# A mixture-of-experts kernel: tables that put the first 16 batches' rows first, 17 batches summed beside the last tiles, and a longer fill behind each return

**Profiler page.** How to read it: one execution, slowest core, us unless ns; L and a number is a source line. 1 busy time by engine, 2 the same in 40 slices (tenths; PEclk the granted TensorE clock), 3 DMA queues, 4 the chain that set the end, 5 groups by cost and what they waited for, 6 DMA issues and landing times.

```text
span 366.5 us, 14080 instructions
## 1 busy us (share of the span) xinstructions
PE 339.8 (93%) x3585; PEld 288.0 (79%) x3586; DVE 308.6 (84%) x1042; ACT 291.3 (79%) x851; POOL 251.4 (69%) x415
## 2 busy tenths in 40 slices
PE   7899999999999999999998999999999999999950
PEld 4467777777777787768775689999999999999940
DVE  6778999999999999999989978788666666667887
ACT  4899999999999999999997776666566666666671
POOL 6631487787768777777774457888888766576650
PEclk9999999999999999999999999999999999999995
DMA  4122033213322311030000121222222222228917
GB/s 96 46 85 81 2 105 105 79 46 110 98 62 67 105 48 48 25 107 25 26 32 17 38 76 60 63 83 74 89 84 81 66 72 73 66 72 248 283 38 229
DMA packets 42601, 29.39 MB, mean 80 GB/s; under 512 B 5459, under 2 KB 39327, under 8 KB 42544
## 3 DMA queue, kind: packets, MB, share of 16 engines
q1 hardware_dynamic: 35792, 18.99, 19.2%
q0 software_dynamic: 4320, 8.53, 6.6%
q10 hardware_dynamic: 2432, 1.18, 1.1%
HBM read 17.53 MB, written 11.62 MB: 80 GB/s over the span
## 4 chain that ended last, share of the span: by engine, by line
PE 72%; DVE 16%; issue 6%; ACT 3%; POOL 1%; DVEq 1%; ACTq 0%; POOLq 0%
PE ps_s L755 16%; PE ps_s L766 15%; PE ps_t L646 11%; PE ps_o L657 6%; PE ps_s L630 5%; PE ps_s L620 4%; DVE mx L1339 3%; PE ps_t L748 2%; PE ps_x L677 2%; PE ps_x L716 2%; PE ps_o L727 2%; DVE sums L1356 1%; PE ps_o L671 1%; DVE x L1616 1%; PE ps_o L733 1%
## 5 line engine op out<-in xcount | busy, mean ns | idle before, releaser
L582 POOL DMA_INDIRECT results<-eo,didx x71 | 69.6, 981 | 29.4 <-DVE didx L1686 15.9
L457 POOL DMA_INDIRECT lists<-rows,slots x64 | 66.8, 1044 | 18.6 <-issue 14.2
L755 PE MATMUL ps_s<-xtT,w1c 128*128 128x128 f32 x568 | 75.3, 276 | 0.1
L766 PE MATMUL ps_s<-w2s,hT 128*128 x568 | 75.1, 275 | 0.0
L1074 ACT ACTIVATE pT<-ps_t 77x512 f32<-77x512 f32 x128 | 74.0, 595 | 0.9 <-PE ps_t L646 0.9
L646 PE MATMUL ps_t<-identf,pr 128*77 128x128 f32 x512 | 72.7, 275 | 0.4 <-ACT pT L1074 0.3
L755 PEld LDWEIGHTS ps_s<-xtT,w1c 128*128 128x128 f32 x568 | 69.1, 192 | 0.4 <-DVE xtT L1705 0.3
L766 PEld LDWEIGHTS ps_s<-w2s,hT 128*128 128x128 f32 x568 | 69.0, 192 | 0.3 <-issue 0.3
L1172 ACT ACTIVATE w1c<-w1s 128x512 f32 x71 | 44.7, 630 | 25.1 <-PE ps_s L755 22.6
L646 PEld LDWEIGHTS ps_t<-identf,pr 128*77 128x77 f32 x512 | 58.5, 147 | 6.9 <-issue 4.6
L1176 ACT ACTIVATE hT<-h 128x512 f32<-128x512 f32 x71 | 44.7, 629 | 22.0 <-DVE h L1723 20.0
(11 more groups left out here) (217 smaller groups left out, 609.6 us busy)
## 6 DMA issues: line engine op xcount, KB each, us to landing
xt<-lists SPq DMA_DIRECT2D x71, 66.0 KB
ys<-results SPq DMA_DIRECT2D x15, 256.0 KB, 3.7
xin<-in_x_dram SPq DMA_DIRECT2D x16, 128.0 KB
w1s<-in_L_ffn_W_dram SPq DMA_DIRECT2D x8, 256.0 KB
w2s<-in_L_ffn_W_dram SPq DMA_DIRECT2D x8, 256.0 KB
out_dram<-x SPq DMA_DIRECT2D x5, 256.0 KB, 4.6
cin<-in_ctx_dram SPq DMA_DIRECT2D x16, 77.0 KB
results<-eo,didx POOLq DMA_INDIRECT x71
```

The source lines that it names most:

```text
L457: nc.gpsimd.indirect_dma_start(lists, bass.IndirectOffsetOnAxis(ap=slots[:, r, s * TOPK + k:s * TOPK + k + 1], axis=0), rows[:, r, s, k, : ...
L582: nc.gpsimd.indirect_dma_start(results, bass.IndirectOffsetOnAxis(ap=didx[:, r:r + 1], axis=0), eo[:, r, :], None, bounds_check=TOPK * NTO ...
L755: last = nc.tensor.matmul(ps_s[:, r, c * P:(c + 1) * P], w1c[:, r, c * P:(c + 1) * P], xtT[:, r, :], start=True, stop=True)
L766: last = nc.tensor.matmul(ps_s[:, 2 + r, 0:D], hT[:, r, c * P:(c + 1) * P], w2s[:, bass.ds(e + c * D, D)], start=(c == 0), stop=(c == FC - 1))
```

**Timings so far.**

| what | value |
|---|---|
| time, median of 3 (range) | 367.69 us (367.22 to 368.12) |
| the profiled execution: own time, span | 368.32 us, 366.5 us |
| busy: PE, DVE, ACT, POOL | 93%, 84%, 79%, 69% |
| 340 to 350 us: PE, DVE, ACT, POOL busy | 10.00, 8.93, 5.95, 6.42 us |
| 350 to 358 us: PE, DVE, ACT, POOL busy; DMA share | 2.82, 6.95, 6.95, 4.30 us; 0.15 |
| 358 to 366 us: PE, DVE, ACT, POOL busy; DMA share | 0.00, 5.91, 1.12, 0.00 us; 0.90 |

**Task.**

```python
x = x + xattn(layernorm(x), ctx, ctx, ...)          # 16 heads, mask over the 77 keys
y = layernorm(x)
gate = l2norm(y @ Wp.T) @ l2norm(sim).T / temperature
top_v, top_i = top_k(gate, 2);  p = softmax(top_v)
h  = gelu(y @ W1[e] + b1[e])                        # 128 -> 512
eo = h @ W2[e] + b2[e]                              # 512 -> 128
x = x + p[0] * eo[top_i[0]] + p[1] * eo[top_i[1]]
```

**Modification.** A third count is taken, of the rows of the first 16 batches (`HALF`). The first table now holds first the full tiles that these rows fill or begin, of each expert, then the others of the first 24 batches; the second table takes what is left of the 16 first, then of the 24, of the 28 and of all. So the results of the first 16 batches are complete after 49 tiles, and SyncE loads chunks 0 to 3 from there and chunks 4 and 5 after 55 tiles. VectorE sums 17 batches beside the last 17 tiles, then the three left of chunk 4 by itself; ScalarE helps with chunk 5 alone. The fill behind a return has 480 columns instead of 240, and stands behind all returns but the last (before: none behind the last five but 120 columns behind the last but one).

```diff
+    HALF = NB // 2
+    HALF_DONE = FULL_TILES + NE
-    PARTS = 3
+    PARTS = (2, 4)
-    HEADS = (4, 6)
+    HEADS = (5, 6)
-    EARLY = 11
+    EARLY = 17
-        pace = sb("pace", [P, 6, 416])
+        pace = sb("pace", [P, 6, 480])
-        SUMMED = (0, 1, 2, 3, 6, 4, 5, 7)
+        SUMMED = (0, 1, 2, 3, 4, 6, 5, 7)
...
-            late = PART_DONE + FRING + 1
+            late, later = HALF_DONE + FRING + 1, PART_DONE + FRING + 1
             steps(sp, load_tile, early, late - 1, early, late - 1, FRING)
-            all_returned(sp, PART_DONE)
-            for j in range(late, max(N_TILES, late + PART // CH)):
-                if j < N_TILES:
-                    load_tile(j, j)
-                if j < late + PART // CH:
+            all_returned(sp, HALF_DONE)
+            for j in range(late, N_TILES):
+                if j == later:
+                    all_returned(sp, PART_DONE)
+                load_tile(j, j)
+                if j - late < HALF // CH:
                     load_results(sp, j - late)
+                elif 0 <= j - later < (PART - HALF) // CH:
+                    load_results(sp, HALF // CH + j - later)
             store(sp, 0)
             all_returned(sp, MOST_DONE)
             load_results(sp, PART // CH)
             for c in range(1, EARLY // CH):
                 store(sp, c)
             late_results(sp, 0)
-            for c in (EARLY // CH, 3, 6):
+            for c in (4, 6):
                 store(sp, c)
...
             def give_back(j, m):
                 r = m % FRING
                 after_tile(pool, FE["didx_ready"], j)
+                after(pool, FE["paced"], j - 2, N_TILES - 1)
                 after_tile(pool, FE["eo_ready"], j)
-                after(pool, FE["paced"], j - 2, N_TILES - 5)
                 settled(pool)
...
-                if not known(j) or j < N_TILES - 5:
-                    nc.gpsimd.memset(pace[:, m % 2, 0:240], 0.0).then_inc(FE["paced"], 1)
-                elif j == N_TILES - 2:
-                    nc.gpsimd.memset(pace[:, m % 2, 0:120], 0.0).then_inc(FE["paced"], 1)
+                if has(j, 1, N_TILES):
+                    nc.gpsimd.memset(pace[:, m % 2, 0:480], 0.0).then_inc(FE["paced"], 1)
...
-                if known(J - 0) and J - 0 == PART // 2 + 3:
-                    after_b(pe, E["subA"], 2 * (J - 0) - 1)
-                    count_rows(PART // 2 - 1, ps_s[:, 0, 512 - NE:512])
+                if J in (HALF // 2 + 3, PART // 2 + 3):
+                    after_b(pe, E["subA"], 2 * J - 1)
+                    count_rows(J - 4, ps_s[:, 0, 512 - NE:512])
...
-            act.wait_ge(p_step, 3)
-            scaled(3, 0)
-            scaled(3, 1)
             act.wait_ge(E["diff_ready"], NP)
             nc.scalar.activation(expd[:, PART:NB], diff[:, PART:NB], ACT.Exp).then_inc(exp_ready, 1)
-            scaled(4, 0)
-            scaled(4, 1)
+            act.wait_ge(p_step, 3)
+            scaled(5, 0)
+            scaled(5, 1)
             late_results(act, 1)
-            after_y(act, 5)
-            scaled(5, 1)
-            for c in (4, 5):
-                store(act, c)
+            store(act, 5)
             store(act, NB // CH - 1, CH // 2, CH)
...
                 elif part == 0 and stage == 2:
-                    written(nc.vector.tensor_copy(edges[:, 0:2, :], tiles_i[:, 1, :, :]))
+                    written(nc.vector.tensor_tensor(tiles0[:, 0, :], half_tiles[:, :], tiles_i[:, 1, 0, :], ALU.min),
+                            nc.vector.tensor_copy(tiles0[:, 1, :], tiles_i[:, 1, 0, :]),
+                            nc.vector.tensor_copy(edges[:, 2, :], tiles_i[:, 1, 1, :]),
+                            nc.vector.tensor_tensor(todo[:, 0:NE], half_tiles[:, :], tiles_i[:, 1, 0, :], ALU.min))
                 elif part == 0 and stage == 3:
-                    written(nc.vector.tensor_tensor_scan(cum[:, 0:W], ones16[:, 0:W], now, 0.0, ALU.mult, ALU.add))
+                    written(nc.vector.tensor_tensor(todo[:, NE:W], tiles0[:, 1, :], tiles0[:, 0, :], ALU.subtract))
+                elif part == 0 and stage == 4:
+                    written(nc.vector.tensor_tensor_scan(cum[:, 0:W], ones16[:, 0:W], todo[:, 0:W], 0.0, ALU.mult, ALU.add))
...
+            def half_table(stage):
+                if stage == 0:
+                    dve.wait_ge(cnt_copied, 1)
+                    written(nc.vector.tensor_scalar(tiles_i[:, 0, 0, :], cnt[:, 0, :], float(P - 1), None, ALU.add))
+                    return
+                dve.wait_ge(tab_step, tab_steps[0])
+                if stage == 1:
+                    written(nc.vector.tensor_scalar(tiles_i[:, 1, 0, :], tiles_i[:, 0, 0, :], P.bit_length() - 1, None,
+                                                    ALU.arith_shift_right))
+                else:
+                    written(nc.vector.tensor_copy(half_tiles[:, :], tiles_i[:, 1, 0, :]))
...
             second_sum(EARLY - 1)
-            first_sum(EARLY)
-            second_sum(EARLY)
-            dve.wait_ge(weighted, 1)
-            wide_sum(3, 0)
-            dve.wait_ge(weighted, 2)
-            wide_sum(3, 1)
+            for b in range(EARLY, 5 * CH):
+                first_sum(b)
+                second_sum(b)
             for stage in range(3):
                 chances(1, stage)
             dve.wait_ge(p_step, 6)
-            for c in SUMMED[4:]:
+            for c in SUMMED[5:]:
                 after_y(dve, c)
-                if c == 4:
-                    dve.wait_ge(weighted, 3)
+                if c == 5:
+                    dve.wait_ge(weighted, 1)
                     wide_sum(c, 0)
-                    dve.wait_ge(weighted, 4)
-                    wide_sum(c, 1)
-                elif c == 5:
-                    for b in range(c * CH, (c + 1) * CH):
-                        first_sum(b)
-                    dve.wait_ge(weighted, 5)
+                    dve.wait_ge(weighted, 2)
                     wide_sum(c, 1)
                 else:
                     for b in range(c * CH, (c + 1) * CH):
```

More of the change, by code:

```diff
@@ L49, in xattn_moe_kernel @@
     PART_DONE = (PART * S * TOPK + NE * (P - 1)) // P
+    HALF = NB // 2
+    HALF_DONE = FULL_TILES + NE
     MOST = NB - 4
     MOST_DONE = (MOST * S * TOPK + NE * (P - 1)) // P
+    assert HALF * S * TOPK + NE * (P - 1) < FULL_TILES * P
     PART_TILES = [FULL_TILES, N_TILES - FULL_TILES]
@@ L92, in xattn_moe_kernel @@
         neghalf = sb("neghalf", [P, 1])
-        iota_e = sb("iota_e", [P, PARTS * NE])
-        list_base = sb("list_base", [P, PARTS, NE])
+        iota_e = sb("iota_e", [P, PARTS[1] * NE])
+        list_base = sb("list_base", [P, PARTS[1], NE])
         iota_p = sb("iota_p", [P, 1])
@@ L171, in xattn_moe_kernel @@
         slots = sb("slots", [P, RING, 2 * TOPK], i32)
-        cnt = sb("cnt", [P, 2, NE])
-        cnt0 = sb("cnt0", [P, NE])
+        cnt = sb("cnt", [P, 4, NE])
+        tiles0 = sb("tiles0", [P, 2, NE])
+        half_tiles = sb("half_tiles", [P, NE])
         tiles_i = sb("tiles_i", [P, 2, 2, NE], i32)
[L176 to L180, removed]
+        edges = sb("edges", [P, 1 + PARTS[1], NE])
+        todo = sb("todo", [P, PARTS[1] * NE])
+        cum = sb("cum", [P, PARTS[1] * NE])
+        ones16 = sb("ones16", [P, PARTS[1] * NE])
         upto = sb("upto", [P, NE])
-        ahead = sb("ahead", [P, PARTS * NE])
-        starts = sb("starts", [P, 3, PARTS, NE])
-        cmp = sb("cmp", [P, PARTS * NE])
+        ahead = sb("ahead", [P, PARTS[1] * NE])
+        starts = sb("starts", [P, 3, PARTS[1], NE])
+        cmp = sb("cmp", [P, PARTS[1] * NE])
         which = sb("which", [P, 1])
-        oh_t = sb("oh_t", [P, PARTS * NE])
-        start_oh = sb("start_oh", [P, 3, PARTS * NE])
+        oh_t = sb("oh_t", [P, PARTS[1] * NE])
+        start_oh = sb("start_oh", [P, 3, PARTS[1] * NE])
         start = sb("start", [P, 3])
@@ L437, in _ @@
                                     pattern=[[1, P]], channel_multiplier=-1).then_inc(consts, 1)
-            nc.gpsimd.iota(iota_e[:, :], [[1, PARTS * NE]], base=0, channel_multiplier=0,
+            nc.gpsimd.iota(iota_e[:, :], [[1, PARTS[1] * NE]], base=0, channel_multiplier=0,
                            allow_small_or_imprecise_dtypes=True).then_inc(consts, 1)
-            nc.gpsimd.iota(starts[:, 2, :, :], [[0, PARTS], [F, NE]], base=0, channel_multiplier=0,
+            nc.gpsimd.iota(starts[:, 2, :, :], [[0, PARTS[1]], [F, NE]], base=0, channel_multiplier=0,
                            allow_small_or_imprecise_dtypes=True).then_inc(consts, 1)
-            nc.gpsimd.iota(list_base[:, :, :], [[0, PARTS], [REGION, NE]], base=P, channel_multiplier=0,
+            nc.gpsimd.iota(list_base[:, :, :], [[0, PARTS[1]], [REGION, NE]], base=P, channel_multiplier=0,
                            allow_small_or_imprecise_dtypes=True).then_inc(consts, 1)
@@ L526, in spread @@
                     pool.wait_ge(spaced, n - 3)
-                nc.gpsimd.memset(pace[:, 2 + n % 4, :], 0.0).then_inc(spaced, 1)
```

(65 more changed lines are left out.)

**Predicted.** TensorE was taken to bound the expert part, so only the ends count: +0.4 us front, -0.3 us earlier last sums, -0.3 us final stores, about -0.2 us in sum, giving 367.5 us, range 366.2 to 368.8 us.

**Outcome.** The kernel now needs 0.81% more time.

| | before | after |
|---|---|---|
| time, median (range, executions) | 367.40 us (366.78 to 368.12, 10) | 370.30 us (369.85 to 371.01, 10) |
| profiled execution: own time, span | 368.32 us, 366.5 us | 371.62 us, 369.8 us |
| PE, DVE, ACT, POOL busy in 218 to 290 us | 71.35, 53.62, 45.70, 59.57 us | 70.15, 53.69, 44.59, 61.33 us |

The change makes the kernel slower: the ratio is 1.0081, 95% interval 1.0070 to 1.0092. The forecast was 367.5 us, between 366.2 and 368.8 us. The profiled execution of after was itself 1.3 us above its kernel's median, and that of before 0.9 us above its own, so their steps are read for where the time went, and the experiments for how much.

What follows compares the result with a forecast made beforehand.

Steps and rivals of the forecast that it cites:

- In the loop the fill hides inside a tile.: Tile loop: a fill of 480 columns takes about 0.52 us instead of 0.320 us, hidden inside a tile.
- Two fills ahead of the last return make it about 0.8 us later.: End of the tiles: two fills now stand ahead of the last return, starting it about 0.8 us after 354.86 us.
- The load lands in 3.5 us instead of 4.2 us, as fewer stores compete.: Tail: last chunk's load, issued near 358.2 us, lands after 3.5 us with two stores fewer; sums begin 0.3 us earlier.
- The 0.3 us of the last stores: End of the kernel: the final stores meet less traffic and gain another 0.3 us.
- the middle gains nothing from earlier sums: Expert part: TensorE is busy 10.00 of 10.00 us, so six further batches summed beside tiles gain nothing.
- Nine small operations cost 0.4 us at the front.: Tables and early count: about nine small VectorE operations at 0.07 us each, together 0.6 us, 0.4 us reaching TensorE.
- The way to the other side: Front and end: load lands no sooner, 0.8 us of fills plus 0.4 us of front, 368.9 us; chance of slower 0.22.

**Why the prediction was wrong.**

The change cost 2.9 us (ratio 1.0081, interval 1.0070 to 1.0092), and a gain of 0.2 us had been forecast. A return is GpSimd's indirect DMA that gives the result rows of a tile back to HBM, a scatter one that puts rows of a batch into the experts' lists. **The main cause is the fill of 480 columns behind the returns.** Put alone into the kernel before, it made that slower by 1.0080 (1.0063 to 1.0097); with the old fill of 240 columns and everything else changed, the kernel stood at 1.0033 (1.0019 to 1.0047). What the fill costs beside the rest of the change is thus 1.8 us; why it costs 2.9 us alone is open. The second cause is a single operation on 8 columns in the new count. By the runs' ratios the parts are about:

| part | from the ratios | us |
|---|---|---|
| long fills behind the first 29 returns | 1.0081 with them, 1.0053 without | 1.0 |
| long fills ahead of the last returns (behind four of the last five) | 1.0053 with them, 1.0025 without | 1.0 |
| one cast in the count of the first 16 batches | 1.0025 or 1.0033 with it, 1.0005 as a reduce | 0.7 to 1.0 |
| the rest of tables, loads and sums | 1.0005 (0.9996 to 1.0014), so perhaps nothing | 0.2 |

The third row has two starting points: 1.0025 with the cast and long fills behind 37 returns in the middle, 1.0033 with the cast and the old fill throughout. From the first of them the parts add to 2.9 us. Neighbouring intervals of the first two rows touch or all but touch, while the fill as a whole is clear (1.0081 against 1.0025, 1.0015 to 1.0034).

*"In the loop the fill hides inside a tile."* This is the step that failed: the longer fill was priced at nothing between the first tile and the end. For 37 returns that is true: a tile takes about 1.9 us there, and long fills there alone left the ratio at 1.0025, where the old fill throughout had 1.0033. But up to tile 28 eight scatters, each with a fill of its own, stand between the returns. In the kernel before GpSimd was already busy 59.57 of 72.00 us there. With a return at 1.65 us instead of 1.46 us it fell behind, and the return of tile 29 started 7.28 us after its result instead of 2.97 us. Also, a fill is not idle time for others: it moved a return by 0.2 us, and of two VectorE operations on the last batch's rows one, beside that return, took 0.97 us and one, beside the fill, 0.66 us, instead of 0.45 and 0.40 us with short fills; TensorE waited 0.83 us for them. These two are 0.8 us of the 1.4 us that the tiles' results lost among the scatters. With short fills behind the first 29 returns this step was gone, the return of tile 29 started 2.59 us after its result, and the kernel took 369.76 us.

*"Two fills ahead of the last return make it about 0.8 us later."* Right, a little low: it started 2.49 us after the last tile's result instead of 1.46 us, 1.03 us. In the trace nothing made up for it, where the forecast had set a faster load against it and come out ahead. Whether all of it reaches the kernel's time is not settled: with short fills among the scatters, taking the long fills at the end away was worth 1.0 us, but with the old rule at the end (behind the last five returns only one fill of 120 columns) put back alone into the changed kernel the time was 370.24 us against 370.30 us, with an interval of 1.0056 to 1.0099.

*"The load lands in 3.5 us instead of 4.2 us, as fewer stores compete."* Wrong. It was issued at 361.08 us and VectorE could go on at 365.33 us, 4.25 us later. With the old fill it took from 358.37 to 362.80 us, 4.4 us. In the load's stretch the DMA engines were as busy as before, 0.64 against 0.67. So the tail's end is set by this chain: last result, last return, load, sums, store. In the kernel before the load had landed 0.4 us before VectorE was free for its sums, so this was all that fewer sums could give. VectorE's freed time turned into a wait for the load (1.64 us with the old fill), and the tail gained about 0.2 us by that trace. The 0.3 us of the last stores did not come either: from the start of the last sums to the end it took 4.5 us before and after. That the middle gains nothing from earlier sums was right.

*"Nine small operations cost 0.4 us at the front."* The tables' part was near it: 0.43 us was added there. The count of the first 16 batches was missed. Its copy of 8 columns from integer to float took 1.21 us, since GpSimd was at its 1.2 us product of the keys, and about 0.6 us of that stayed (0.3 to 0.9 us in five traces with this copy). A reduce over an axis of one element, in the same place beside the same product, took 0.14 us, nothing was lost at the count, and the kernel's ratio fell from 1.0033 to 1.0005. Small operations were priced by their usual length, and not by what runs beside them.

The Trainium skill bears on the cast and on the row operations: "SBUF — State Buffer", section "Who interferes with whom", says that copies, casts and tensor_scalar operations of VectorE can enter modes that take a pair of ports shared with GpSimd, the loser waiting for the other's whole instruction, while tensor_reduce on trn2 never does. The traces agree for the cast and the reduce: the cast took 0.90 to 1.54 us in five traces and ended 0.03 to 0.04 us behind the product each time, the reduce took 0.14 us. The slow row operations were TENSOR_SCALARs, one beside a return and one beside a fill; but not every such meeting cost time, as the first took 0.45 us where it began 0.3 us into the return and 0.97 us where it began 0.1 us into it.

The way to the other side that had been named, 0.8 us of fills at the end and 0.4 us of front without any gain, 368.9 us, had the right direction; it lacked the long fills among the scatters and the cast. By its own numbers it came to less at the end: a load issued near 358.2 us that takes 4.2 us lands at 362.4 us, 0.4 us and not 0.8 us behind the 362.00 us of before.

**What to carry to other kernels.**

A filler on GpSimd is priced against the stretch in which that engine has most to do, not against the steady loop; where it has no slack, each tenth of a microsecond adds up over the returns, a longer fill moves what follows it against the other engines, and the fills behind the last returns lie on the end's own chain. Before work is moved away from behind the last step, the chain that ends the kernel has to be followed: sums that only fill the wait for a load give back nothing. A tiny copy or cast on VectorE can cost as long as the GpSimd operation beside it; a form that doesn't wait (here a reduce of one element) is worth a try.

**What the runs showed of the hardware.**

A cast of 128 x 8 numbers took 0.90, 0.95, 0.97, 1.21 and 1.54 us in five traces, each time with GpSimd in a product of 1.21 to 1.23 us, and ended 0.03 to 0.04 us behind it; the same conversion as a reduce took 0.14 us beside the same product. A TENSOR_SCALAR of 128 x 256 numbers took 0.97 us in the three traces in which it began 0.1 us behind the start of an indirect DMA on GpSimd, and 0.45 us in the five in which it began 0.3 us behind it. And doubling the fill from 240 to 480 columns lengthened it by only 0.20 us, from 0.320 to 0.524 us.
